# Expert rows split into fp16 halves where they are written, and loaded through a DMA transpose

**Profiler page.** How to read it: one execution, slowest core, us unless ns; L and a number is a source line. 1 busy time by engine, 2 the same in 40 slices (tenths; PEclk the granted TensorE clock), 3 DMA queues, 4 the chain that set the end, 5 groups by cost and what they waited for, 6 DMA issues and landing times. The chain is left out here.

```text
span 734.2 us, 18114 instructions
## 1 busy us (share of the span) xinstructions
PE 653.7 (89%) x4788; PEld 470.8 (64%) x4789; DVE 503.4 (69%) x1517; ACT 322.8 (44%) x599; POOL 287.4 (39%) x363
## 2 busy tenths in 40 slices
PE   1599899999898999999916999999999999999991
PEld 1267566666565667777716777777777777776760
DVE  4957677676676777667662777776777667776771
ACT  3646566665564653333302443343334333443331
POOL 3564354444354441111120244344344434343443
PEclk9889999999999999999967999999999999999997
DMA  8457678677576674646143233332233323332332
GB/s 288 159 179 275 235 243 273 208 271 255 198 260 246 205 279 148 217 156 206 47 156 78 38 69 54 64 72 51 57 72 72 62 46 72 72 68 44 71 43 29
DMA packets 53386, 103.49 MB, mean 141 GB/s; under 512 B 5421, under 2 KB 45675, under 8 KB 50155
## 3 DMA queue, kind: packets, MB, share of 16 engines
q1 hardware_dynamic: 40058, 84.71, 35.3%
q0 software_dynamic: 12064, 17.18, 12.3%
q10 hardware_dynamic: 1232, 1.20, 0.5%
HBM read 80.36 MB, written 22.71 MB: 140 GB/s over the span
## 5 line engine op out<-in xcount | busy, mean ns | idle before, releaser
L794 PE MATMUL acc<-hid,adjT 128*128 128x512 f16 x676 | 233.6, 386 | 9.2 <-POOL hid L483 9.2
L796 PE MATMUL acc<-hid,adjT 128*128 128x256 f16 x676 | 186.8, 276 | 0.0
L1117 PE MATMUL tp<-adj_in,w1s 128*128 128x256 f16 (+1 forms) x1488 | 160.2, 265 | 2.7 <-issue 2.1
L1132 PE MATMUL acc<-w2s,hid 128*128 x456 | 149.9, 379 | 2.2 <-issue 1.2
L1117 PEld LDWEIGHTS tp<-adj_in,w1s 128*128 x1488 | 137.4, 98 | 21.9 <-issue 4.8
L416 ACT ACTIVATE adjT<-tp 128x640 f16<-128x640 f32 (+1 forms) x156 | 97.7, 627 | 89.3 <-PE tp L779 82.0
L653 DVE SCALAR_TENSOR_TENSOR adjT<-tp,adjT 128x640 f16<-128x640 f32 (+1 forms) x156 | 112.9, 729 | 33.3 <-ACT adjT L416 32.3
L779 PE MATMUL tp<-ident,adj_in 128*128 128x128 f32 x676 | 105.4, 284 | 31.5 <-DVE adjT L653 20.0
L980 POOL DMA_INDIRECT out_dram<-adj_in,zi x62 | 96.8, 1560 | 91.4 <-ACT adj_in L932 78.2
L1134 PE MATMUL acc<-w2s,hid 128*128 x456 | 124.3, 273 | 0.0
L779 PEld LDWEIGHTS tp<-ident,adj_in 128*128 128x128 f32 x676 | 79.8, 145 | 59.3 <-DVE adjT L653 29.1
(11 more groups left out here) (132 smaller groups left out, 628.8 us busy)
## 6 DMA issues: line engine op xcount, KB each, us to landing
adj_in<-in_adj_dram SPq DMA_DIRECT2D x24, 1663.5 KB, 9.4
wst<-in_L_ffn_W_dram SPq DMA_DIRECT2D x32, 512.0 KB
adj_in<-x_rows SPq DMA_DIRECT2D x31, 260.0 KB, 3.3
hid<-in_L_ffn_b_dram SPq DMA_DIRECT2D x31, 128.0 KB
out_dram<-xin SPq DMA_DIRECT2D x26, 128.0 KB, 3.5
xin<-in_x_dram SPq DMA_DIRECT2D x25, 128.0 KB
x_rows<-padrow POOLq DMA_DIRECT2D x7, 260.0 KB, 3.9
adj_in<-in_adj_dram SPq DMA_DIRECT2D x1, 1455.6 KB, 8.0
```

What stands on the lines that cost most here:

```text
L794: nc.tensor.matmul(acc[s][:, :, :], adjT[:, g % NBUF, 0, b * P:(b + 1) * P], hid[:, blk, :, :], start=(blk == 0), stop=False, skip_group_c ...
L796: last = nc.tensor.matmul(acc[s][:, 1, :], adjT[:, g % NBUF, 1, b * P:(b + 1) * P], hid[:, blk, 0, :], start=False, stop=(blk == NT - 1), ...
L1117: last = nc.tensor.matmul(h_ps[c // 2][:, c % 2, slots], w, xT[:, s, xv, k, slots], start=(k == 0 and n == 0), stop=(k == KD - 1 and n == 2))
L1132: nc.tensor.matmul(acc[h][:, :, :], hsp[:, s, 0, c, at], w, start=(c == 0), stop=False, skip_group_check=True)
```

**Timings so far.**

| what | value |
|---|---|
| measured time, median of 3 runs | 740.78 us |
| span of the profiled execution | 734.2 us |
| TensorE matmul busy | 653.7 us (89%) |
| VectorE, ScalarE, GpSimd busy | 503.4, 322.8, 287.4 us |
| load of the 256 rows of an expert tile, `adj_in<-x_rows` | x31, 260.0 KB each, 3.3 us from issue to landing |
| DMA queues' bytes and packets in the whole run | 103.49 MB, 53386 packets |

**Reference program.**

```python
x = x + adj @ (layernorm(x) * W)              # x (3327, 256), adj (3327, 3327), about 1% of it not zero
n = layernorm(x)
gate = n @ Wg + bg                            # 8 experts
topk_scores, topk_idx = top_k(gate, 2)
w = softmax(topk_scores)
h = relu(n @ W1[e] + b1[e])                   # hidden 1024, for the 2 chosen experts of each row
x = x + sum over the 2 of w * (h @ W2[e] + b2[e])
```

**Modification.** The row tile's normalised values go to a buffer of their own (`norm`, one buffer, fp32, scaled by 32). ScalarE copies it as fp16 into the row buffer and GpSimd writes the rest (value less high part) beside it, so that a row of `x_rows` has the same 1,040 bytes: 256 high halves, 256 low halves and 4 fp32 words. In the second block SyncE loads these halves with a DMA transpose straight into `xT`, and the 4 words with a second load into `meta`; the four TensorE transposes, ScalarE's copies and VectorE's subtraction of each tile are gone.

```diff
 XROWS = DUMP + TOPK
 
-C_SLO, C_SHI, C_ELO, C_TOK, XW = D, D + 1, D + 2, D + 3, D + 4
+C_SLO, C_SHI, C_ELO, C_TOK, XW = 0, 1, 2, 3, D + 4
+META = XW - D
 OROWS = NP + S
...
         sd_x, rstd_x, shift_x = (wst[:, 0, 224 + 32 * n:224 + 32 * n + NT] for n in range(3))
 
 
+        row_meta = row[:, :, D:XW]
+        row_x = row[:, :, 0:D].bitcast(f16)
+        pad_meta = padrow[:, :, D:XW]
+        norm = wrow[:, :]
+
         tp = [pb(f"tp{i}", [P, 1024]) for i in range(2)]
         acc = [pb(f"acc{i}", [P, 2, D]) for i in range(2)]
         small = pb("small", [P, 512])
...
         yrow = pool_t[:, 0:2 * NH * D].rearrange("p (s h d) -> p s h d", s=2, h=NH)
-        xr = pool_t[:, 1024:1024 + 2 * NH * XW].rearrange("p (s h w) -> p s h w", s=2, h=NH)
         h32 = pool_t[:, 3584:3584 + KB * 2 * S].rearrange("p (a c n) -> p a c n", a=KB, c=2)
-        xT = pool_t[:, 2560:3584].bitcast(f16).rearrange("p (s v k n) -> p s v k n", s=2, v=2, k=KD)
+        xT = pool_t[:, 2048:3072].bitcast(f16).rearrange("p (s c n) -> p s c n", s=2, c=2 * KD)
         pool_w = wst[:, :, :].rearrange("p a b -> p (a b)")
         cmp_n = pool_w[:, 0:E * NT].rearrange("p (e k) -> p e k", e=E)
...
                             if weights and g in (1, 4):
                                 split(r - 1, 2 * s + (g == 4))
 
                 def root(i, s):
                     act.wait_ge(mv2, i + 1)
-                    nc.scalar.activation(sd[:, :], mv[:, 1:2], ACT.Sqrt, bias=epsc[:, :]).then_inc(sd2, 1)
+                    nc.scalar.activation(sd[:, :], mv[:, 1:2], ACT.Sqrt, bias=epsc[:, :], scale=1.0 / S_X ** 2) \
+                        .then_inc(sd2, 1)
 
                 def gate_in(i):
                     act.wait_ge(nT_done, i + 1)
                     need(act, gate_done, i)
                     nc.scalar.activation(x1T[:, :, :], small[:, 0:D].rearrange("p (k n) -> p k n", k=KD),
-                                         ACT.Copy).then_inc(nT_rdy, 1)
+                                         ACT.Copy, scale=1.0 / S_X).then_inc(nT_rdy, 1)
+
+                def row_high(i, s):
+
+                    act.wait_ge(norm2, i + 1)
+                    nc.scalar.activation(row_x[:, s, 0:D], norm, ACT.Copy).then_inc(row_hi, 1)
 
                 def split(e, u):
 
...
                             dispatch(i - 2, s)
+                        if not (isinstance(i, int) and i < 1):
+                            row_low(i - 1, 1 - s)
+
+                def row_low(i, s):
+
+                    pool.wait_ge(row_hi, i + 1)
+                    nc.gpsimd.tensor_tensor(row_x[:, s, D:2 * D], norm, row_x[:, s, 0:D], ALU.subtract) \
+                        .then_inc(row_lo, 1)
 
                 def dispatch(i, s):
 
                     pool.wait_ge(pos_rdy, i + 1)
+                    pool.wait_ge(row_lo, i + 1)
                     for c in range(TOPK):
                         hold(pool)
                         nc.gpsimd.indirect_dma_start(
@@ -537,6 +558,7 @@
                             in_=row[:, s, :], in_offset=None).then_inc(sent[s], 16)
 
                 pairs(pool, body)
+                row_low(NT - 1, 1)
                 dispatch(NT - 2, 0)
                 dispatch(NT - 1, 1)
...
                     dve.wait_ge(sd2, i + 1)
                     nc.vector.reciprocal(rstd[:, :], sd[:, :]).then_inc(rstd2, 1)
                     dve.wait_ge(rstd2, i + 1)
+                    need(dve, row_lo, i)
+                    need(dve, nT_done, i)
                     need(dve, sent[s], 32 * turn)
-                    nc.vector.tensor_scalar(row[:, s, 0:D], xin[:, s, :], mv[:, 0:1], rstd[:, :], ALU.subtract,
+                    nc.vector.tensor_scalar(norm, xin[:, s, :], mv[:, 0:1], rstd[:, :], ALU.subtract,
                                             ALU.mult).then_inc(norm2, 1)
-                    nc.vector.tensor_copy(row[:, s, C_TOK:XW], tok[:, bass.ds(i, 1)]).then_inc(tok_rdy, 1)
+                    nc.vector.tensor_copy(row_meta[:, s, C_TOK:C_TOK + 1], tok[:, bass.ds(i, 1)]).then_inc(tok_rdy, 1)
 
                 def choose(i, s):
 
...
                     pe.wait_ge(norm2, i + 1)
                     need(pe, nT_rdy, i)
                     for k in range(KD):
-                        last = nc.tensor.transpose(small[:, k * P:(k + 1) * P], row[:, s, k * P:(k + 1) * P],
-                                                   ident[:, :])
+                        last = nc.tensor.transpose(small[:, k * P:(k + 1) * P], norm[:, k * P:(k + 1) * P], ident[:, :])
                     last.then_inc(nT_done, 1)
...
 
                 def load_rows_of(t, s):
 
-                    need(sp, xT_done, t - 1)
-                    need(sp, meta_rdy, t - 1)
+                    need(sp, h_done, KB * (t - 1))
+                    need(sp, sexp_rdy, t - 1)
+                    need(sp, high_rdy, t - 1)
+                    need(sp, zi_rdy, t - 1)
                     r0 = sp.value_load(base_i[0:1, bass.ds(t, 1)], min_val=0, max_val=XROWS - TOPK - S)
                     if isinstance(t, int) and t == 0:
                         sp.wait_ge(pad_st, 16 * E)
-                    sp.dma_start(xr[:, s, :, :], x_rows[bass.ds(r0, S), :].rearrange("(h p) w -> p h w", p=P)) \
-                        .then_inc(xr_ld[s], 16)
+                    sp.dma_start_transpose(out=xT[:, s, :, :], in_=x_rows[bass.ds(r0, S), 0:D].bitcast(f16)) \
+                        .then_inc(xT_ld[s], 16)
+                    sp.dma_start(meta[:, s, :, :],
+                                 x_rows[bass.ds(r0, S), D:XW].rearrange("(h p) w -> p h w", p=P)) \
+                        .then_inc(meta_ld[s], 16)
 
                 def body(t, s, q, have):
                     with have(t) as u:
...
                         nc.scalar.activation(hsp[:, s, 0, 2 * a:2 * a + 2, :], h32[:, a, :, :], ACT.Relu) \
                             .then_inc(h_hi, 1)
 
-                def copy_meta(t, s):
-
-                    need(act, zi_rdy, t - 1)
...
-                    act.wait_ge(meta_rdy, t + 1)
+                    act.wait_ge(meta_ld[s], 16 * (q + 1))
                     nc.scalar.activation(sexp[:, s, :, :], meta[:, s, :, 0:TOPK], ACT.Exp).then_inc(sexp_rdy, 1)
 
                 def weigh(t, s):
@@ -936,28 +953,22 @@
                     if there(t - 1):
                         with have(t - 1) as u:
                             weigh(u, 1 - s)
-                    with have(t + 2) as u:
-                        x_hi(u, s)
-                        copy_meta(u, s)
                     with have(t + 1) as u:
-                        exps(u, 1 - s)
+                        exps(u, 1 - s, q + s)
                         hidden_hi(u, 1 - s)
 
...
                 hidden_hi(0, 0)
                 tiles(act, body)
 
             @block.gpsimd
             def _(pool):
-                def gate_weights(t, s):
-
-                    pool.wait_ge(meta_rdy, t + 1)
...
                             result(u, 1 - s, q + s - 1)
-                    with have(t + 2) as u:
-                        x_lo(u, s)
                     with have(t) as u:
                         weights(u, s)
...
                 tiles(dve, body)
 
             @block.tensor
             def _(pe):
                 nc.tensor.transpose(b1_ps, b1r[:, :], ident[0:E * KH, 0:E * KH]).then_inc(b1_done, 1)
-
-                def turn(t, s, q):
-                    pe.wait_ge(xr_ld[s], 16 * (q + 1))
-                    need(pe, xT_lo, t)
-                    for k in range(KD):
-                        for h in range(NH):
-                            last = nc.tensor.transpose(xT_ps[:, k, h * P:(h + 1) * P],
-                                                       xr[:, s, h, k * P:(k + 1) * P], ident[:, :])
-                    last.then_inc(xT_done, 1)
 
                 def load_code(t):
                     if isinstance(t, int) and t == 0:
@@ -1098,23 +1091,23 @@
...
                     with pe.Else():
                         product((v - E).with_bounds(min_val=0, max_val=E - 1), 1)
 
-                def up(t, s, v):
-                    in_halves(t, v, lambda e, halves: up_halves(t, s, e, halves))
+                def up(t, s, q, v):
+                    in_halves(t, v, lambda e, halves: up_halves(t, s, q, e, halves))
 
                 def down(t, s, v):
                     in_halves(t, v, lambda e, halves: down_halves(t, s, e, halves))
 
-                def up_halves(t, s, e, halves):
+                def up_halves(t, s, q, e, halves):
 
                     slots = slice(0, halves * P)
-                    pe.wait_ge(xT_lo, t + 1)
+                    pe.wait_ge(xT_ld[s], 16 * (q + 1))
                     for c in range(KH):
                         if c % 2 == 0:
                             need(pe, h32_rdy, KB * (t - 1) + c // 2 + 1)
                         for k in range(KD):
                             for n, (wv, xv) in enumerate(((0, 0), (0, 1), (1, 0))):
```

(74 more changed lines are left out.)

**Predicted.** TensorE was taken to pace the expert stage (busy 318.3 of 323.2 us). From 740.8 us, 12.8 us for transposes and 1.5 us at the start were subtracted, nothing added for the adjacency stage: 726.5 us, predicted as 726, range 719 to 743 us.

**After the run.** Change in run time: +2.4%.

The kernel after takes 754.76 us (median of 4 runs, 753.52 to 756.19); the kernel before takes 742.21 us in the same comparison (4 runs). The ratio is 1.0236, 95% interval 1.0201 to 1.0272: slower by 2.4%. The spans of the two profiled executions differ by 2.4% as well, 734.2 and 751.8 us.

The account below looks back on a forecast made before the run.

Parts of the forecast that it names:

- The only way to a slower time that the prediction named: Expert stage: transposed loads at 13.2 us each would pace it, about 827 us in all; slower by over 1%: chance 0.17.
- this step: Expert stage loads: released about two tiles ahead, latency hidden; one must land every 10.0 us, plain load takes 3.3 us.
- I count nothing here: Adjacency stage, each row tile: added ScalarE copy (about 0.38 us, 1.3 us idle there) and GpSimd subtraction cost nothing.

**Why the prediction was wrong.**

The forecast was 726 us, from 12.8 us for TensorE transposes taken out of the expert tiles, 1.5 us at that stage's start, and nothing for the work added to the adjacency stage. The measured time was 754.76 us against 742.21 us of the kernel before. The expert stage gained what was forecast, and more; the loss is in the adjacency stage, where GpSimd's added subtraction pushed VectorE's short operations into a long operation of GpSimd.

- **The gain in the expert stage was right.** TensorE paced it, and without the four transposes (0.44 us a tile) the stretch from the first up product to the last matmul went from 323.2 to 309.9 us, 13.3 us against 12.8 forecast. At the start the size was half of the truth: all 2.9 us between warm-up and first product went, 1.5 had been counted.
- **The loads kept up.** The only way to a slower time that the prediction named was transposed loads of over 10 us each. The first one was issued at 424.03 us, and the up product that needs it began at 428.15 us, so it had landed within 4.1 us; later full tiles follow each other in 10.44 us where they took 10.88 before, and TensorE shows no wait for a load. The packet counts fit pieces of 256 bytes, as was said: the whole run has 40,672 more packets under 512 bytes, 1,312 for each of 31 tiles, and 256 rows in four pieces would make 1,024 of them. One reading in this step was off: each load was said to be released about two tiles ahead of its use, and the transposed loads from the third on were issued 6.7 to 11.8 us ahead of their up product, about one tile. The rest of the step held all the same. The Trainium skill, "Advanced Engine Details and Errata", section "X-Bar Transpose (TRN2)", says that such transposes are as fast as regular DMAs. The bound of 4.1 us doesn't contradict it, the plain load having taken 3.3 us; the trace has no landing time of its own for the transposed load.
- **The step that failed: "I count nothing here" for the adjacency stage.** The stage in which the adjacency is multiplied lost 34.0 us. The reading checked that ScalarE had 1.3 us of idle time for the new copy, which held: that copy added alone to the kernel before gave a ratio of 1.0001. It did not check what GpSimd's new subtraction would run beside.
- **The main cause.** GpSimd's new pass of 0.69 us in each row tile ran beside VectorE's gating chain, the short operations that pick each row's experts, and delayed it by 0.6 us on average (the cast and the operation behind it took 0.53 and 0.51 us instead of 0.24 and 0.16). The chain had ended 0.2 to 0.4 us before GpSimd's 2.1 us subtraction of expert weights began, in 10 of the 16 tiles that have one. Now in 15 tiles one of its last short operations met that subtraction and stood still until it ended (2.08 us instead of 0.16 in one of them), in front of the adjacency split that TensorE waits for. TensorE waited 23.4 us more and ran at a granted clock of 0.94 instead of 0.99 in the stretch from 60 to 300 us. Added alone to the kernel before, the pass cost 32.6 us (768.57 against 735.99 us). With the pass left out of the kernel after, the time was 722.19 us. With the pass in place and only the weight subtraction held back until the chain had ended, the kernel took 720.77 us, a ratio of 0.978 to the kernel before.
- **The lock between the two engines.** The chain's operations that stood still were `both` and `junk<-hot,below`, each with two inputs in SBUF; the adjacency split, which reads one of its inputs from PSUM, kept its 0.68 to 0.69 us in the 17 places where it ran wholly inside a weight subtraction. The Trainium skill, "SBUF — State Buffer", section "Who interferes with whom", says that a VectorE instruction with two SBUF inputs contends with a GpSimd instruction that reads SBUF, that the ports they share are an exclusive lock, and that the order of issue decides who is blocked. The trace agrees: `junk<-hot,below` began 0.08 us behind the start of a subtraction of 2.14 us and lasted 2.08 us, to 0.02 us past its end. Two inputs in SBUF are not needed for it, though: in the kernel before, the normalisation of a row tile, with one tensor input and two scalars for each row, lasted 2.34 us instead of 0.41 beside a weight subtraction, and by the profile it had begun 0.07 us ahead of it.
- **What could have been read beforehand.** The trace of the kernel before shows the 0.4 us between the end of the chain (206.73 us) and the weight subtraction (207.10 us). It also has such meetings already. In the step that works out where each row goes, `junk<-hot,place` on 8 columns lasts 428 ns on average from 60 to 300 us, against 164 ns in the kernel after; and each of the three normalisations that ran beside a weight subtraction stands in a tile in which TensorE waits for 2.6 to 2.9 us.
- **What stays open.** How the 34 us divide between TensorE's waits (23.4 us more) and its lower clock was not tried by a run; both went together in each kernel that avoided the meeting. An estimate from the granted clock: summed over the slices of 1 us from 60 to 300 us, what was missing to full speed comes to 12.0 us in the kernel after and 3.4 us before, so 8.5 us more, and with the waits 31.9 us. Not shown by a run either is that the normalisations beside the weight subtraction cause the waits of over 2.6 us that remain with the pass ahead of the scatters: they stand in the same four tiles, as they do in the same three of the kernel before, but no kernel took them away alone.

**What to carry to other kernels.**

Before adding even a short operation to GpSimd, lay its slot on the timeline beside VectorE's operations on SBUF, the short ones with two SBUF inputs above all, and look for the next long GpSimd operation behind them: here the cost was that operation's length, 2.1 us, in each tile in which the margin was smaller than the push. When the margin is a few tenths of a microsecond, fix the order with a wait instead of leaving it to chance; here one wait turned a ratio of 1.024 into 0.978. A DMA transpose in place of TensorE transposes is worth its slot on TensorE, where TensorE sets the pace and the load is issued about a tile ahead, as here.

**What the runs showed of the hardware that I had not expected.**

- A VectorE operation on 8 columns lasts 2.08 us instead of 0.16 when it starts just behind the start of a 2.14 us GpSimd subtraction. A cast of 2 columns lasted 0.49 us beside GpSimd's work, instead of 0.17.
- A wait of about 2.5 us in TensorE in each of 15 weight tiles went with a granted clock of 0.94 from 60 to 300 us, with stretches at the lower level of 1.2 GHz behind such waits; more than 20 waits of under 1 us went with 1.00 in the same stretch (in the kernel with the weight subtraction held back).
- A normalisation of 256 columns on VectorE, 0.41 us when alone, lasted up to 2.34 us beside a 2.12 us GpSimd subtraction.
- One transposed load of 256 x 512 fp16 keeps SyncE's queue for 1.26 us at issue in the median (1.25 to 1.34, and 2.71 once), where most of the plain loads took 0.37 or 0.38 us. The DMA share of the expert stage rose from 0.32 to 0.42 at the same bytes in the whole run (103.5 MB) but 86,122 packets instead of 53,386. TensorE had no wait for these loads.
